# Attends of four units in one group, with six places for the probabilities

**Profiler page.** The page is one execution under the profiler, slowest core; times in us unless marked ns, Lnnn a source line. Parts: engine busy times, 40 slices in busy tenths (PEclk is TensorE's granted clock), DMA queues, the critical chain, the costliest instruction groups (busy, mean ns, idle before and its releaser), DMA issues. The chain is left out here.

```text
span 2840.9 us, 41353 instructions
## 1 busy us (share of the span) xinstructions
PE 2720.8 (96%) x14360; PEld 1830.7 (64%) x14360; DVE 1729.6 (61%) x3134; ACT 1599.8 (56%) x2825; POOL 465.8 (16%) x333
## 2 busy tenths in 40 slices
PE   6899999999999999999999978999999999999998
PEld 5446556556556546556555536788888888888886
DVE  6655665565566566556655624656666666666665
ACT  2555665665665665665665654545555555555553
POOL 4122223322322222322222231000000000000000
PEclk9999999999999999999999998999999999999999
DMA  4121123212212212222131140001010100100000
GB/s 117 38 46 53 25 53 89 46 39 83 46 53 68 46 53 68 46 69 71 28 94 35 46 156 30 1 38 38 8 37 7 37 22 29 37 7 37 7 22 15
DMA packets 40499, 130.51 MB, mean 46 GB/s; under 512 B 6777, under 2 KB 16129, under 8 KB 35073
## 3 DMA queue, kind: packets, MB, share of 16 engines
q1 hardware_dynamic: 36112, 112.59, 14.6%
q0 software_dynamic: 4208, 15.73, 2.1%
HBM read 43.89 MB, written 33.55 MB: 27 GB/s over the span
## 5 line engine op out<-in xcount | busy, mean ns | idle before, releaser
L1478 DVE TENSOR_REDUCE row_max<-bank 128x1 f32<-128x512 f32 x1024 | 657.6, 685 | 401.8 <-PE bank L830 391.5
L1234 ACT ACTIVATE prob<-bank 128x512 f32<-128x512 f32 x1024 | 556.7, 596 | 251.2 <-PE bank L881 248.3
L863 PE MATMUL bank<-prob,v 128*32 128x512 f32 x2048 | 494.0, 603 | 0.0
L863 PE MATMUL bank<-prob,ones 128*32 128x512 f32 x2048 | 493.4, 603 | 0.0
L830 PE MATMUL bank<-stack 96*128 96x512 f32 x1024 | 392.7, 451 | 15.3 <-DVE row_max L1478 6.4
L881 PE MATMUL bank<-stack 98*128 98x512 f32 x1024 | 377.9, 438 | 22.0 <-ACT prob L1234 12.0
L1969 ACT ACTIVATE z<-z,norm_shift,norm_scale 128x512 f32<-128x512 f32 x256 | 199.5, 779 | 265.9 <-DVE h_lo L2019 261.5
L1958 ACT ACTIVATE z<-z,norm_shift,norm_scale 128x512 f32<-128x512 f32 x256 | 199.3, 778 | 231.1 <-DVE h_lo L2004 166.4
L830 PEld LDWEIGHTS bank<-stack 96*128 96x128 f32 x1024 | 185.4, 189 | 221.3 <-issue 138.1
L2004 DVE TENSOR_TENSOR h_lo<-z,h_hi 128x512 fp32r<-128x512 f32 x256 | 176.7, 690 | 230.9 <-ACT h_hi L1960 230.8
L881 PEld LDWEIGHTS bank<-stack 98*128 98x128 f32 x1024 | 187.0, 190 | 137.2 <-ACT prob L1234 64.2
(11 more groups left out here) (238 smaller groups left out, 4503.0 us busy)
## 6 DMA issues: line engine op xcount, KB each, us to landing
stack<-qk_parts SPq DMA_DIRECT2D x192, 256.0 KB, 4.9
xin<-x SPq DMA_DIRECT2D x8, 1024.0 KB, 5.7
x<-x SPq DMA_DIRECT2D x8, 1024.0 KB, 5.0
tokens_after_attention<-x SPq DMA_DIRECT2D x8, 1024.0 KB, 3.9
x_normed<-tokens_normed SPq DMA_DIRECT2D x8, 1024.0 KB, 4.8
tokens<-tokens_after_attention SPq DMA_DIRECT2D x8, 1024.0 KB, 4.8
out<-tokens POOLq DMA_DIRECT2D x16, 512.0 KB, 3.2
normed_sum_over_batches<-xn_padded POOLq DMA_DIRECT2D x7, 1024.0 KB, 12.0
```

The costliest lines, as they stand in the source:

```text
L863: last = pe.matmul(O[half][col:col + HD, :], ones[:, 0:HD] if i else v[:, t, h * HD:(h + 1) * HD], prob[:, u % 4, ab, :], start=t == 0, st ...
L1234: act.activation(prob[:, u % 4, ab, :], T[ab].tile[:, :], ACT.Exp, scale=HEAD_SCALE)\
L1478: dve.tensor_reduce(mx[:, h % 2, t, half:half + 1], M[MAX_BANK[(h, t, half)]].tile[:, :], AXX, ALU.max).then_inc(M[MAX_BANK[(h, t, half)]] ...
```

**Old kernel.**

| | us |
|---|---|
| median of three runs (lowest, highest) | 2842.91 (2841.36, 2847.22) |
| the profiled execution's own time | 2842.5 |
| its span | 2840.9 |
| TensorE matmul busy | 2720.8 (96%) |
| VectorE busy | 1729.6 (61%) |
| ScalarE busy | 1599.8 (56%) |
| GpSimd busy | 465.8 (16%) |

**Computes.**

```python
q, k, v = (to_heads(t) for t in jnp.split(qkv, 3, axis=1))      # 8 heads of 32 channels
attn = softmax(einsum('bnd,bmd->bnm', q, k) / sqrt(hd))         # 1024 x 1024 per head
attn_out = einsum('bnm,bmd->bnd', attn, v)
v_diff = v
for _ in range(3):
    v_diff = einsum('nm,bmd->bnd', L_hat, v_diff)
out = alpha * attn_out + (1 - alpha) * v_diff
x = x + einsum('bchw,oc->bohw', out, proj_w) + proj_b
# then windowed attention, then the experts
```

**Patch.** Attends run at every fourth unit, for four units (three the first time), instead of at every second unit for two. `prob` gets six places instead of four, which is the room that `attended` and `denominators` had; these move under the room of the expert weights, where the lower half of the mixed values (`fl`) was. The lower half is now written over `v_diffused`, from which it is computed. The draining of a finished half comes two units later, and the four projections of the first quad of heads (units 34, 36, 38, 42) move to units 36, 40, 41 and 44. The table of row halves and two entries of `BLOCKS_AT` are new. The columns of the diffused values are written once the last output projection of the image before is done.

```diff
--- before.py
+++ after.py
@@ -50,8 +50,8 @@
 QK = ((0, 0), (0, 1), (1, 0), (1, 1))
 START_BANK = dict(zip(QK, (5, 6, 7, 4)))
 SECOND_QUAD_AT = dict(zip((0, 2, 4, 6), QK))
-FIRST_QUAD_AT = dict(zip((34, 36, 38, 42), QK))
-DRAIN_AT = {NT + 1: 0, 1: 1}
+FIRST_QUAD_AT = dict(zip((36, 40, 41, 44), QK))
+DRAIN_AT = {NT + 3: 0, 3: 1}
 MIX_AT = {UNITS + 11: (0, 0), 2 * UNITS + 3: (0, 1), 3 * UNITS + 11: (1, 0)}
 MIX_HI_AT = {2 * UNITS - 1: (0, 0), 2 * UNITS + 8: (0, 1), 4 * UNITS - 2: (1, 0)}
 MIX_LO_AT = {2 * UNITS: (0, 0), 2 * UNITS + 9: (0, 1), 4 * UNITS - 1: (1, 0)}
@@ -75,8 +75,8 @@
 TAIL_WEIGHTS = (5, 6, 7)
 
 
-BLOCKS_AT = ((8, 9, 11, 12), (13, 14, 16, 17), (18, 19, 21, 22), (24, 25, 27, 28), (29, 30, 32, 33),
-             (34, 35, 37, 38), (40, 41, 43, 44), (45, 46, 47, 48), (49, 51, 53, 54))
+BLOCKS_AT = ((8, 9, 11, 12), (13, 14, 15, 16), (18, 19, 21, 22), (24, 25, 27, 28), (29, 30, 32, 33),
+             (34, 35, 37, 38), (40, 41, 43, 43), (45, 46, 47, 48), (49, 51, 53, 54))
 LAST_NORM_AT = 55
 assert len(BLOCKS_AT) == NBLK and LAST_NORM_AT > BLOCKS_AT[-1][-1]
 
@@ -123,11 +123,14 @@
 POST = post_stages()
 
 
-
-ROW_HALVES = (("3010", "0000", "0111", "0001", "0230", "0200", "2010", "0000", "0032", "0010", "0000", "0000", "0300", "0302", "0000", "0000"),
-              ("0000", "0010", "0032", "0011", "0010", "2000", "2021", "0001", "0100", "3200", "0100", "1010", "2011", "0100", "1000", "0000"),
-              ("0000", "0000", "0030", "2030", "0020", "1100", "1020", "1000", "2000", "2010", "1000", "2100", "0110", "2300", "0000", "0000"),
-              ("0000", "0000", "1002", "3014", "0002", "1030", "0100", "1000", "0030", "0200", "0100", "1100", "0200", "1000", "2000", "0000"))
+SLOTS, ATTENDED = 6, 4
+
+
+
+ROW_HALVES = (("2001", "0010", "0300", "2000", "0200", "1101", "1020", "1000", "0030", "1200", "0000", "0012", "0000", "0122", "0000", "0000"),
+              ("0000", "0012", "0202", "0000", "0020", "1210", "0001", "2000", "0210", "2200", "0010", "1020", "3000", "0011", "0000", "0000"),
+              ("0000", "0000", "0300", "3020", "0110", "1011", "1010", "0001", "1010", "0310", "0000", "2021", "0000", "1121", "0000", "0000"),
+              ("0000", "0003", "0012", "0101", "0003", "0500", "0021", "0200", "0010", "0210", "0010", "0101", "0003", "0100", "0000", "0000"))
 
 
 EARLY, MIDDLE, BETWEEN, LATE = range(4)
@@ -267,23 +270,23 @@
 
         foldh = over("fold_hi", [P, CT, N], F32R, ysum_at)
         foldl = over("fold_lo", [P, CT, N], F32R, xin_at)
-        split, _ = under("mix_parts", [P, 2, CT, N], F32R)
-        fh, fl = split[:, 0], split[:, 1]
+        fh, _ = under("mix_hi", [P, CT, N], F32R)
+        att, _ = under("attended", [P, N])
+        den, _ = under("denominators", [P, N])
         qk, _ = under("qk_parts", [P, 4, N], F32R)
         stack = [under(f"stack{s}", [P, 2, N], F32R)[0] for s in range(QUAD)]
         xf, xf_at, x0h, x0l, x0_at, xf_landed, x0h_made, x0l_made = first_x
         v = over("v", [P, NT, C], F32, xf_at)
         unfold = sb("unfolded_y", [P, 2, H, HW])
         vd = over("v_diffused", [P, CT, N], F32, x0_at)
+        fl = over("mix_lo", [P, CT, N], F32R, x0_at)
         mx = sb("row_max", [P, 2, NT, 2])
         mrow = sb("row_max_whole", [P, 2, NT])
         td = sb("shift_parts", [NT, 2, P])
 
         _, room_at = sb_at("room", [P, 6 * N])
         vf = [over(f"v_folded_{part}", [P, 4, FT, C], F32R, room_at + k * 8192) for k, part in enumerate(("hi", "lo"))]
-        prob = over("prob", [P, 4, 2, HALF], F32, room_at)
-        att = over("attended", [P, N], F32, room_at + 16384)
-        den = over("denominators", [P, N], F32, room_at + 20480)
+        prob = over("prob", [P, SLOTS, 2, HALF], F32, room_at)
         raw_w = over("expert_w_raw", [P, E, 3, CT, C], F32, expert_w_at + 4 * E * 3 * CT * C)
         wr = sb("gate_w", [P, CT, E])
         feat = vd
@@ -620,7 +623,7 @@
             sp.wait_ge(prob_used, FREE + B * ALL_UNITS)
             sp.wait_ge(n_stored, FREE_DMA + 16)
             sp.dma_start(xf[:, :, :], n_d[0]).then_inc(xf_landed, 16)
-            sp.wait_ge(mixl_made, FREE + B * 4)
+            sp.wait_ge(tail_mixed, 2 * CT)
             sp.wait_ge(feat_done, FREE + B - 1)
             sp.dma_start(feat[:, :, :], feat_d).then_inc(feat_in, 16)
             sp.wait_ge(tail_block_out, NBLK)
@@ -675,11 +678,11 @@
                 link.done(pool.tensor_tensor(unfold[:, :, 0:HH, :], plus, minus, ALU.add))
                 link.done(pool.tensor_tensor(unfold[:, :, H - 1:HH - 1:-1, :], plus, minus, ALU.subtract))
 
-            def unfold_columns(b, c):
+            def unfold_columns(b, c, post):
                 pool.wait_ge(pool_unfold, b * 4 + 2 * c + 2)
-                if c == 0:
-
-                    pool.wait_ge(mixl_made, FREE + b * 4)
+                if c == 0 and post:
+
+                    Y.wait_ready(pool, b - 1, ("proj", 1, CT - 1))
                 to = vd[:, c, :].rearrange("p (y x) -> p y x", y=H)
                 pool.tensor_tensor(to[:, :, 0:HW], unfold[:, 0], unfold[:, 1], ALU.add).then_inc(vd_made, 1)
                 pool.tensor_tensor(to[:, :, W - 1:HW - 1:-1], unfold[:, 0], unfold[:, 1], ALU.subtract).then_inc(vd_made, 1)
@@ -721,7 +724,7 @@
                     if n in UNFOLD_ROWS_AT:
                         unfold_rows(b, UNFOLD_ROWS_AT[n])
                     if n in UNFOLD_COLUMNS_AT:
-                        unfold_columns(b, UNFOLD_COLUMNS_AT[n])
+                        unfold_columns(b, UNFOLD_COLUMNS_AT[n], post)
                     if n in MIX_AT:
                         mix_on(pool, b, *MIX_AT[n])
                     if n in MIX_LO_AT:
@@ -861,7 +864,7 @@
                         h = 2 * pair + ab
                         col = (ab + 2 * ((pair + i) % 2)) * HD
                         last = pe.matmul(O[half][col:col + HD, :], ones[:, 0:HD] if i else v[:, t, h * HD:(h + 1) * HD],
-                                         prob[:, u % 4, ab, :], start=t == 0, stop=t == NT - 1, tile_position=(0, col))
+                                         prob[:, (pair * UNITS + u) % SLOTS, ab, :], start=t == 0, stop=t == NT - 1, tile_position=(0, col))
                 last.then_inc(prob_used, 1)
 
             def project_mix(b, half, m):
@@ -904,11 +907,9 @@
                     if pair + 1 < PAIRS or ahead:
                         row_halves(next_pair(b, pair), pair, u, EARLY)
                     scores(b, pair, u)
-                    if u % 2 and n > 1:
-                        for last in (n - 2, n - 1):
+                    if n % ATTENDED == ATTENDED - 1:
+                        for last in range(max(n - ATTENDED, 0), n):
                             attend(b, *divmod(last, UNITS), ahead)
-                    elif u % 2:
-                        attend(b, 0, 0, ahead)
                     if pair + 1 < PAIRS or ahead:
                         to = next_pair(b, pair)
                         row_halves(to, pair, u, MIDDLE)
@@ -1228,10 +1229,10 @@
 
             def exps(b, pair, u):
 
-                act.wait_ge(prob_used, FREE + b * ALL_UNITS + max(pair * UNITS + u - 3, 0))
+                act.wait_ge(prob_used, FREE + b * ALL_UNITS + max(pair * UNITS + u + 1 - SLOTS, 0))
                 for ab in range(2):
                     T[ab].wait_ready(act, b, ("score", pair, u))
-                    act.activation(prob[:, u % 4, ab, :], T[ab].tile[:, :], ACT.Exp, scale=HEAD_SCALE)\
+                    act.activation(prob[:, (pair * UNITS + u) % SLOTS, ab, :], T[ab].tile[:, :], ACT.Exp, scale=HEAD_SCALE)\
                         .then_inc(T[ab].free, 1)
 
             def post(b, who, n, stages=POST):
```

**Effect.** New time over old: 1.0111, so slower.

The changed kernel took 2872.09 us (median of four runs, 2869.02 to 2885.49) against 2842.14 us, a ratio of 1.0111 with a 95% interval of 1.0077 to 1.0145. The forecast was 2819 us.

A forecast was written before the change was run, and what follows sets the result against it. TensorE was taken to bound the attention loop. From 2842.9 us, 28 us saved on borders and 4 us added for waits on exponentials gave about 2819 us, range 2801 to 2843 us.

The forecast's parts named there:

- the price of the stretch without attends: Attention loop: ScalarE's 8.1 us of work fits about 9.5 us without attends; added waiting costs 4 us over eight turns.
- the slack of the moved stages: Attention loop: moved mix, drain and projection steps and mix parts over `v_diffused` have many units of slack; no cost entered.
- TensorE sets the pace: Attention loop: TensorE is busy 202.04 of about 208 us a turn, so only its work or new waits move the end.
- The saving on borders: Between full matmuls and attends: 128 fewer visits at 0.2 to 0.23 us each save 26 to 29 us.
- the row maxima cost nothing more: Behind the four attends: row maxima get only three banks of work, which the new row-halves table spreads; put at zero.
- The slower rival: Stretch without attends: ScalarE and VectorE fall behind, 128 waits of 0.35 us cost 45 us, giving 2860 us; slower 0.09.

**Why the forecast of a gain failed.**

**The main cause.** Between the attends TensorE runs full matmuls, among them the scores, whose exponentials ScalarE takes, and the row halves, whose maxima VectorE takes. The change makes the borders between full matmuls and attends fewer, as it should, and loses more than that saves, because TensorE has to wait for the engines that it used to cover, ScalarE's exponentials above all. With the row maxima and the exponentials cut to a quarter of their columns in both kernels, TensorE's work being the same, the change took 2771.6 us and the kernel before 2777.0 us: the 30 us of loss are gone (-5.4 us). With the maxima alone cut, 21.8 us of loss were left (2831.3 against 2809.6 us). So shortening VectorE's maxima takes 8 us off the difference, and shortening ScalarE's exponentials on top another 27 us; the exponentials were not cut alone. The lower clock is a loss beside these: with both cut, the change still had a mean granted clock of 0.979 to 0.984 against 0.985 to 0.990.

The steps that failed are two, the price of the stretch without attends and the slack of the moved stages. With the moved stages and the six places, but attends in pairs and the old table, the kernel took 21.6 us more than before. Groups of four with their table on top make it 30 us, 8.4 us more (two projections move as well), though the borders save 30 to 37 us. So by this estimate what the groups of four cost in waits and clock is 38 to 45 us, where the forecast had 4 us.

**That TensorE sets the pace: right.** In the middle turns at full clock it was busy 199.5 to 200.1 of 205.4 to 208.2 us in both kernels.

**The saving on borders, put at 26 to 29 us: right in kind, and close.** By the medians of one middle turn a full matmul ahead of an attend occupies 0.327 instead of 0.231 us, the first step of a run 0.453 and the last 0.543 instead of 0.427 us. That is 0.24 us a visit and 30 us for 128 visits. Laid out over one middle turn, waits that fall on the borders included, the time above 0.231 and 0.427 us fell from 9.3 to 4.6 us, and eight turns make it 37 us. With maxima and exponentials both cut, 2.5 us of the 4.7 us a turn come through in the one middle turn at full clock, and 1.0 us a turn over all six. The Trainium skill ("TensorEngine Tiling (Array Packing)", Key Properties) has a reason for such borders: a change of the tiling mode drains the array. The trace agrees, in that the last attend step gives way to a full matmul after 0.55 us and to another attend step after 0.43 us.

**That the moved stages "have slack of many units": wrong, about 22 us when they moved without the groups.** With the q and k projections of the first four heads moved by two units and nothing else, the kernel before took 2853.1 us instead of 2839.8 us. Their bank is also that of the attends of a new half, which now stop for VectorE's part of the last projection, 0.43 us a turn; the rest of the 13 us is not traced, except that the first turn had 4.0 us of it, at a clock of 0.96 instead of 0.98. With the later drains, the six places and the moved mix parts on top, and still no group of four and no new table, it took 2862.6 us. A drain now stands ahead of a small copy on ScalarE for which TensorE waits 1.13 us. In the change itself that wait is 0.35 us a turn and the one for the projection does not show, so the 22 us cannot simply be taken as part of the 30 us. The slack of a stage in units says nothing of whom it pushes back on its own engine.

**That the stretch without attends costs 4 us: wrong, the largest miss.** It was read from averages, 8.1 us of ScalarE's work in 13 us. In the trace of the change ScalarE is idle for 3.54 us during four attends, then has exponentials and 2.3 us of normalising in a row, and TensorE waits 1.36 us. Over the six middle turns the weight loads of scores were held for ScalarE 186 times, 64.9 us, against 99 times, 41.4 us. The forecast went by the gaps between matmuls (5.2 us in 1300 us). Laid out, the time ahead of scores above 0.231 us is 11 us in a middle turn of either kernel, but before 1.0 us of it were waits for landings, which the change no longer has there, so that the waits for ScalarE grew by about as much. Cutting the exponentials, after the maxima, took 5.3 us a middle turn off this time in the change and 2.8 us in the kernel before. The weight loads show more of the places, but not the price: with groups of four and the old table they were held for 52.4 us only, and that kernel took 2925.7 us.

**That the row maxima cost nothing more, since the table spreads them: wrong in size.** The time ahead of row halves above 0.231 us a matmul went from 5.5 to 10.9 us in a middle turn. With the maxima cut to a quarter in both kernels it still went from 3.6 to 7.6 us (in turns at a clock of 0.98 to 0.99 in the change), so VectorE's three banks explain only about 1.4 of these 5.4 us. Another 1.2 us are waits for landings of `stack`, most of which before fell on scores. The table is needed: groups of four with the old one took 2925.7 us. It fits groups of four only: with attends in pairs the new one took 2892.1 us and the old one 2862.6 us.

**The clock, which the forecast left out.** In the first turn, which has no windowed attention to fill TensorE, the granted clock went from 0.98 to 0.90, 41 us at 1.2 GHz instead of 8 us, and the turn from 190.5 to 205.2 us. Half of the 33 us, 16.5 us, is more than the whole difference of 14.7 us. It goes with the groups in the main: with pairs in the first turn alone its clock was 0.97 and its length 198.4 us. It was not a single run's: the mean granted clock of the change was 0.976 to 0.981 in four runs, that of the kernel before 0.982 to 0.991 in all of its runs beside the experiments. The Trainium skill ("TensorE: Matmul & The Clock Gate", Terms) prices such time as the throttled time times one minus the ratio of the clocks, by which the estimate of 16.5 us goes too. The trace does not test it closely: the 14.7 us also hold saved borders and new waits, and going back to pairs in the first turn took away 29 us at 1.2 GHz and gave 6.8 us. The same page (A second HAM failure mode: psum-queue depth-cycling) tells of a kernel that goes back and forth between the clocks because TensorE pauses often between bursts. The trace agrees in part: in the first turn the clock fell right behind the wait of 1.36 us in a stretch without attends. But with maxima and exponentials cut, the weight loads' waits for the two engines in the middle turns fell from 110.4 to 20.0 us, and the mean clock of the change stayed at 0.979 to 0.984. There the clock fell at waits of 1.6 to 1.9 us for landings of `stack`. What exactly lowers it was not tried by itself.

**The slower rival, 0.35 us for each group and 2860 us: right in kind, short in size** against 2872.1 us, since it had neither the clock nor the moved stages.

**Left open.** How the 8 us between late drains, six places and moved mix parts are shared; how much the moved stages cost within the change; what cutting the exponentials alone would give; and whether an order of ScalarE's stages exists that lets groups of four gain what their borders save.

**What to carry to other kernels.**

Work that one engine does in pieces is also the cover under which the others do theirs. Before pieces are put together, ask of every engine that feeds the bare stretch what it must do there, in its own program order and with its longest stage in it; averages over the turn can't tell. And a stage that must move to make room, here drains and projections by two units, is part of the price: run it alone first, as it may cost nearly as much as the main idea brings.

**What the runs showed that was not expected.**

- Moving the second and third q and k projections of the first four heads from units 40 and 41 to 38 and 40, in a kernel with groups of four from the second turn on, took four of six middle turns to a granted clock of 0.97 or 0.98 and from 208.6 to between 211.9 and 214.7 us, while the other two stayed at 1.00.
- With the row maxima over a quarter of their columns and nothing else, the change had no middle turn at full clock in its profile (that of its slowest run), although these turns were shorter, 207.0 us on average against 208.1 us: mean clock 0.975 to 0.980 over seven runs, against 0.986 to 0.988 for the kernel before with the same edit.
- With maxima and exponentials both cut, the clock of the change fell in five of six middle turns at a wait of 1.6 to 1.9 us for a landing of `stack`.
- The table of row halves and the grouping belong together by 83 us: going from old to new it costs 29.5 us with pairs and saves 53.6 us with groups of four.
